# Segment attention: the order of the context products and the next unit's gather products on TensorE

**Profile.** One profiled execution on the slowest core, in us unless ns is written; L12 is line 12 of the kernel. 1 busy time (PEld: TensorE's weight loads), 2 busy tenths in 40 slices (PEclk: granted clock), 3 DMA queues, 4 the chain that ended last, 5 costly groups with the idle time before them and its releaser, 6 DMA issues.

```text
span 1197.2 us, 18752 instructions
## 1 busy us (share of the span) xinstructions
PE 894.4 (75%) x6874; PEld 538.9 (45%) x6874; DVE 649.3 (54%) x1989; ACT 449.4 (38%) x762; POOL 342.8 (29%) x445
## 2 busy tenths in 40 slices
PE   4788888786772398998887655664268899988984
PEld 2344444475551266777776322221124444444442
DVE  3545564452768465766756455453155666665542
ACT  2555665532241164431111222122114555555552
POOL 2011123324536243444533223223111212112111
PEclk8888998898885598988977667667659999999987
DMA  9100000123210000000000000000122221212200
GB/s 354 41 1 1 1 11 14 41 78 89 58 40 20 3 1 1 1 1 1 2 1 1 0 0 1 0 1 9 54 90 72 77 66 49 76 62 78 77 11 18
DMA packets 41173, 44.91 MB, mean 38 GB/s; under 512 B 3412, under 2 KB 34260, under 8 KB 40660
## 3 DMA queue, kind: packets, MB, share of 16 engines
q1 hardware_dynamic: 38168, 39.09, 9.9%
q0 software_dynamic: 2048, 4.20, 1.1%
q10 hardware_dynamic: 864, 0.39, 0.1%
HBM read 26.76 MB, written 16.52 MB: 36 GB/s over the span
## 4 chain that ended last, share of the span: by engine, by line
PE 51%; DVE 24%; POOL 8%; issue 6%; ACT 4%; DMA 3%; SPq 2%; POOLq 0%; DVEq 0%; ACTq 0%
PE BANK L1976 4%; DVE xn L175 4%; PE BANK L1980 3%; PE BANK L195 3%; PE BANK L2317 3%; PE BANK L287 3%; PE BANK L2293 2%; PE BANK L2299 2%; PE BANK L2275 2%; PE BANK L1641 2%; DVE shared L2426 2%; SPq L2221 2%; PE BANK L2281 2%; DVE arena L2008 2%; DVE arena L361 2%
## 5 line engine op out<-in xcount | busy, mean ns | idle before, releaser
L2426 DVE TENSOR_REDUCE shared<-BANK 128x6 f32<-128x768 f32 x128 | 121.9, 954 | 108.4 <-PE BANK L2281 108.3
L339 ACT ACTIVATE shared<-BANK 128x1024 f32<-128x1024 f32 x128 | 125.2, 1025 | 91.2 <-PE BANK L270 90.9
L2545 ACT ACTIVATE z_mem<-BANK 128x768 f32<-128x768 f32 x128 | 103.2, 809 | 98.4 <-PE BANK L2299 97.1
L2008 DVE SCALAR_TENSOR_TENSOR arena<-BANK,arena 128x128 f32<-128x128 f32 x96 | 28.9, 345 | 89.7 <-ACT arena L2045 89.7
L1976 PE MATMUL BANK<-e_M,xT 128*128 128x512 f32 x64 | 55.5, 966 | 28.9 <-DVE tmp L2008 21.7
L2275 PE MATMUL BANK<-W 128*128 128x256 bf16 x256 | 55.1, 301 | 29.1 <-issue 22.7
L287 PE MATMUL BANK<-shared,arena 128*32 128x256 f32 x1024 | 76.0, 419 | 0.2 <-ACT shared L339 0.2
L2045 ACT ACTIVATE arena<-BANK,arena 128x128 f32<-128x128 f32 x128 | 36.5, 377 | 83.2 <-PE BANK L1980 83.2
L175 DVE TENSOR_SCALAR xn<-X,mv,rstd 128x128 f32<-128x128 f32 x96 | 60.7, 695 | 2.8 <-POOL rstd L168 2.8
L2293 PE MATMUL BANK<-W 128*128 128x256 bf16 x256 | 51.7, 285 | 8.6 <-DVE tmp L2416 6.8
L270 PE MATMUL BANK<-arena 32*128 32x256 bf16 x512 | 49.6, 288 | 10.1 <-ACT shared L339 7.2
(11 more groups left out here) (314 smaller groups left out, 1963.3 us busy)
## 6 DMA issues: line engine op xcount, KB each, us to landing
z_dramq<-arena SPq DMA_DIRECT2D x16, 192.0 KB, 2.4
z_dramk<-arena SPq DMA_DIRECT2D x16, 192.0 KB, 2.6
arena<-z_dramq SPq DMA_DIRECT2D x32, 96.0 KB
arena<-z_dramk SPq DMA_DIRECT2D x32, 96.0 KB
f_in<-f_none SPq DMA_DIRECT2D x2, 1472.0 KB, 23.4
arena<-f_in SPq DMA_DIRECT2D x10, 256.0 KB, 3.0
f_out<-arena SPq DMA_DIRECT2D x10, 256.0 KB, 2.4
W<-w_dram SPq DMA_DIRECT2D x1, 2291.5 KB, 11.5
```

The lines of the kernel that those rows point to most:

```text
L339: act.activation(a_w[n % RING_W].rearrange("p r k s -> p (r k s)"), BANK[:, 2 * (n % 2):2 * (n % 2) + 2, :].rearrange("p b s -> p (b s)"), ...
L2426: dve.tensor_reduce(z_mx[S % 2][:, d, :, :], BANK[:, k:k + 2, 0:P + SEQ].rearrange("p r (m c) -> p r m c", m=3), AX.X, ALU.max).then_inc(z ...
L2545: act.activation(z_e[:, n % RING_E, :, :], BANK[:, k:k + 2, 0:P + SEQ], ACT.Exp).then_inc(z_exp, 1)
```

**Timings so far.**

- Time before, median of 3 runs: 1208.09 us (1205.91 to 1208.35)
- The profiled execution: its own time: 1199.2 us
- Its span, first to last instruction: 1197.2 us
- Mean granted TensorE clock: 0.826
- Busy: TensorE / weight load / DVE / ScalarE / GpSimd: 894.4 / 538.9 / 649.3 / 449.4 / 342.8 us
- First gather product of the layer / last one, start: 520.1 / 632.8 us

**Reference program.**

```python
qkv = (x @ Wqkv + bqkv).reshape(B, M, 3, H, D)
...
Ksel = k[:, :, idx0, :] * mask0[None, None, :, :, None]
Vsel = v[:, :, idx0, :] * mask0[None, None, :, :, None]
qm = q[:, :, mrm, :] * scale
scores = jnp.einsum('bhnmd,bhnsd->bhnms', qm, Ksel)
scores = jnp.where(mask_k[None, None], scores, -1000000000.0)
sexp = jnp.exp(scores - jnp.max(scores, axis=3, keepdims=True))
acc = jnp.einsum('bhnms,bhnsd->bhnmd', sexp, Vsel)
lsum = 1e-06 + jnp.sum(sexp, axis=-1)
out = acc / lsum[..., None]
...
return out @ Wproj + bproj
...
x = x + _L2_attn_ref(_layernorm(x, axis=-1), ...)
```

**Change tried.** In each step of the loop TensorE's program has `context(u - 1)` ahead of `gather(u)` instead of behind it. The branches for the first and the last step are swapped with them: the value product of the layer before stands ahead of the first gather, and the last unit's context products stand ahead of the next layer's first transposes. No instruction is added, removed or changed, and the programs of the other engines stay as they are.

```diff
                 pe.wait_ge(h_set, h_last[0])
                 for u in range(UNITS + 1):
+                    if u:
+                        context(u - 1)
+                    else:
+                        m_value_pe(pe, UNITS - 1)
                     if u < UNITS:
                         gather(u)
                     else:
                         e_turn_pe(pe, 0)
-                    if u:
-                        context(u - 1)
-                    else:
-                        m_value_pe(pe, UNITS - 1)
                     if u < UNITS:
                         keys(u)
                     else:
```

**Predicted.** A chain of all engines, not one engine's work, was taken to set the 13.8 us step. Seven steps' 30 us, 2.5 at the ends and 6 for the clock summed to +38.5 us: 1246 us, range 1232 to 1263.

**After the run.** Change in run time: +2.6%.

| | before | after |
|---|---|---|
| Time, median of 4 runs each | 1207.0 us (1196.52 to 1208.35) | 1235.0 us (1232.65 to 1236.78) |
| Ratio, 95% interval | | 1.0256 (1.0202 to 1.0309) |
| Span of the profiled execution | 1197.2 us | 1231.8 us |
| Mean granted TensorE clock | 0.826 | 0.822 |

The change costs 28 us by the medians; the interval of the ratio, times 1207, is 24 to 37 us.

What follows compares the result with a forecast made beforehand.

Steps and rivals of the forecast that it cites:

- The step's shift: In each loop step, the division moves from 570.6 to 574.9, 4.3 us later; seven steps make 30 us.
- DVE's order holds the division: In each loop step, DVE's program keeps the spreading first, so gather, copies and spreading all come ahead of the division.
- The two ends of the loop: First step: value products ahead of the gather; last: transposes behind the context products; 1.2 us each, 2.5 in all.
- The longer pause lowers the clock: TensorE's idle time before its first products grows from 2.38 to 5.0 us; two or three added falls cost 6 us.
- The way to the other side: Context products first gain up to 1.7 us a slow-clock step; three with division following give 1203 us; faster 0.02.

**Why the prediction was right, but for the size of the clock's part.**

The forecast was a slower kernel, 1246 us, 38.5 us above the 1208 known then; measured were 1235.0, 28.0 above 1207.0. In the two profiled executions the layer of the change grew by 31.9 us, but the profiled one of the kernel before was 7.8 us faster than its median.

**The main cause.** In the old order TensorE gathered the next unit while DVE and ScalarE did the softmax that the context products wait for, so at full clock the gather cost nothing (it just fitted: the gather ended at about 568.6, the exponential at 568.4). In the new order TensorE stands still for those 5 us, and the gather runs behind the context products, where ScalarE's copies, DVE's spreading and, behind these, the division wait for it. With TensorE's clock held at its upper level by idle products, a step took 13.81 us in the old order and 17.88 in the new one: 4.07 us, in seven steps 28.5 of the 29.2 us by which the loop grew. Leaving out half of the gather took 1.32 us off a step at full clock in the new order and nothing in the old one.

**The step's shift: right.** It was put at 4.3 us from a gather of 2.8, copies and spreading of 1.4 and a hand-over of 0.1; it measured 4.07. With the clock held, the gather's pieces in the chain of waits add up to 2.75 us (578.23 to 580.98), and from the first copy to the division it is 1.36 (581.00 to 582.36), together about 4.1, as the division starts some 0.08 us before the row of the spreading ends.

**DVE's order holds the division: right, but a small part.** Since the spreading stands ahead of the division in DVE's program, the division could not follow the context products, though they were done. The Trainium skill, PSUM — Partial Sum Buffer, section Engine vs sequencer instructions, says of such queues (VectorE is DVE): "ScalarE/VectorE/GpSimdE queues are strict FIFO." The trace of the kernel after agrees: the context products ended at about 577.1, and the division started at 582.06, right behind the spreading. With the division put ahead and the clock held, a step fell by 1.05 us, from 17.88 to 16.83, no more: the key and query products, which wait for the copies, then keep the transposes back in the division's stead.

**The two ends of the loop: right in the sum.** The value products ahead of the first gather and the transposes behind the last context products were put at 1.2 us each, 2.5 in all; they cost 0.9 and 1.8, 2.7 together.

**The longer pause lowers the clock: right; that this adds 6 us: wrong.** TensorE's pause ahead of its first products in a step did grow from 2.38 to 4.99 us, and the clock did fall in every step. But the old order paid as much for its falls: against seven steps at full clock (96.7 and 125.2 us, seven times 13.81 and 17.88) the old loop lost 16.8 us and the new one 17.5, so in these two executions the term is 0.7 us and not 6. The medians point the same way: with the clock held the orders were 30.6 us apart (1183.8 and 1214.4, on one chip), against 28.0 without the idle products.

The prediction charged two or three further falls with 2.7 us each for slower context and gather products. Their number was right, seven steps instead of five; what it left out is that the falls of the old order were dearer, 3.4 us on average against 2.5, as a low stretch lasted longer there. The 2.7 itself was lucky: the four gather products of 1.70 us from which it was worked out began at 550.42, ahead of the fall (the clock was 0.95 in 549 to 551), and wholly at 0.50 the same four took 2.04 (609.88); but in the new order the clock was back before the gather ended. Two stretches show how long it stayed low, the kernel before first, then after, with the softmax beginning at 609.65 and 611.30 (the clock is the third figure from the end):

```profile
609.00:611.00 2.00, 1.12 (x3) 0.97 (x4) 1.97 (x4) 0.00 (x0) 1.19 (x1) 0.50 0.00 0
...
615.00:617.00 2.00, 2.00 (x11) 1.96 (x13) 0.69 (x1) 0.71 (x2) 0.00 (x0) 0.50 0.00 0
617.00:619.00 2.00, 2.00 (x18) 1.67 (x16) 0.19 (x1) 0.00 (x0) 0.00 (x0) 0.50 0.00 0
619.00:621.00 2.00, 2.00 (x5) 0.81 (x5) 1.47 (x4) 0.00 (x0) 0.38 (x1) 0.50 0.00 0
621.00:623.00 2.00, 2.00 (x13) 2.00 (x12) 0.00 (x0) 1.28 (x2) 1.61 (x1) 0.63 0.03 8
```

```profile
613.00:615.00 2.00, 0.86 (x4) 0.86 (x5) 1.59 (x9) 0.63 (x1) 0.22 (x2) 0.50 0.00 0
...
617.00:619.00 2.00, 2.00 (x13) 1.49 (x10) 0.00 (x0) 0.00 (x0) 0.00 (x0) 0.50 0.04 8
619.00:621.00 2.00, 2.00 (x11) 1.75 (x10) 0.00 (x0) 0.00 (x0) 0.00 (x0) 0.82 0.00 0
621.00:623.00 2.00, 1.20 (x8) 0.94 (x8) 0.66 (x2) 0.71 (x2) 0.00 (x0) 1.00 0.00 0
```

Before, the clock stayed at 0.50 for more than 12 us in this step, through the gather, the context products, the keys and the transposes. The slow gather now stood out behind the softmax: the context products started 5.34 us after it (614.99) instead of 2.84. The step took 19.23 us, 5.4 more than at full clock; of the seven steps two lost over 5 us, three 1.6 to 2.6 and two nothing. After, it was back before the division, and each step lost 2.2 to 2.6 us. Why it came back sooner there stays open. The Trainium skill, TensorE: Matmul & The Clock Gate, Part 1, puts it so: "the default state is throttled, and activity releases the throttle." The traces agree in the new order: 0.50 behind a pause of 4.99 us, 1.00 later in the same step, and 1.00 throughout five of the seven steps in which idle products filled that pause. They do not in the old one, and there the measurement decides: in the first stretch TensorE was busy without a break from 611 to 621 us, and the clock stayed at 0.50.

**The way to the other side.** The strongest case for a faster kernel was that context products which start first gain up to 1.7 us in steps with a slow clock. They did start at the exponential's end, 2.84 us after the softmax, where the slow gather had held them until 5.34 in the step above; but the division started 11.3 to 11.7 us after the softmax in the seven steps of the new order, and 5.0 to 9.2 in those of the old one: the gain was never passed on.

**What to carry to other kernels.**

Before two pieces of work on an in-order engine change places, look for what each of them waits for: work whose inputs are ready belongs ahead of work that waits for another engine, since the wait is then paid for with something useful, and whatever hangs on the first piece starts earlier as well. If a pause is moved, count the cost of the clock on both sides from the rows of whole steps, not by the number of falls. Holding the clock with idle work in both versions is a cheap way to tell an order's cost from the clock's.

**What the runs showed of the hardware.**

Idle products alone, two to a step and without any other change, made the kernel before faster: 1183.8 us against 1202.8 (0.982, 0.976 to 0.988). Of that, 14.5 us lie in the loop, six of whose seven steps then ran at the 13.8 us of the full clock. And in the old order with those products, less hidden work made the loop slower in the one run of it: with half of the gather left out, TensorE paused another 1.15 us ahead of the context products, the granted clock was 0.79 to 0.89 in six of the seven steps, and the seven took 107.6 us instead of 99.0. Why a pause of the same 2.38 us is followed by a fall in some steps of the kernel before and not in others was not tried.
